# Masked attention phases: the normalisation moved ahead of the maximum, the output bank moved, TensorE's step reordered

### What is the reference?

```python
q = (Q @ Wq.T + bq).reshape(B, Sq, 16, 8).transpose(0, 2, 1, 3)
k = (K @ Wk.T + bk).reshape(B, Sk, 16, 8).transpose(0, 2, 1, 3)
v = (V @ Wv.T + bv).reshape(B, Sk, 16, 8).transpose(0, 2, 1, 3)
scores = einsum('bhqd,bhkd->bhqk', q, k) / sqrt(8) + mask
out = einsum('bhqk,bhkd->bhqd', softmax(scores), v)
x = x + out.transpose(0, 2, 1, 3).reshape(B, Sq, 128) @ Wo.T + bo
```

### What does the change do?

The output product goes to the start of bank 4, which the turned probabilities also use; so turning a tile's probabilities now waits until the output of two tiles before was added to x, and the scores no longer wait for an output, nor the output for the scores' reader. TensorE turns the attended tile after the probabilities and puts the output's matmuls at the end of its step, behind the attend matmuls. ScalarE copies the attended tile behind the large copy of the turned probabilities. VectorE normalises right behind the mask addition, ahead of the statistics and the maximum, and adds the output between the reciprocals and the division. No computation is added or left out.

```diff
-    out_bank = psum[:, 3, 256:256 + P]
+    out_bank = psum[:, 4, 0:P]
...
             def score(tile):
...
                 wait_tile(pe, scores_read, tile, 1)
-                wait_tile(pe, tile_done, tile, 4)
...
             def turn_probs(tile):
                 wait_tile(pe, probs_ready, tile)
                 wait_tile(pe, turned_kept, tile, 1)
+                wait_tile(pe, tile_done, tile, 2)
...
-            def put_out(tile, scored):
+            def put_out(tile):
                 wait_tile(pe, attended_kept, tile)
-                if scored:
-                    wait_tile(pe, scores_read, scored)
...
             def step(far, ahead, a, b, e, c, d):    # TensorE
                 if b:
                     score(b)
-                if d:
-                    turn_attended(d)
                 if a:
                     turn_inputs(a)
                 if c:
                     turn_probs(c)
+                if d:
+                    turn_attended(d)
                 if a:
                     project(a)
-                if d:
-                    put_out(d, b)
                 if c:
                     attend(c)
+                if d:
+                    put_out(d)
...
             def step(far, ahead, a, b, e, c, d):    # ScalarE
                 if e:
                     exponentials(e)
-                if d:
-                    keep_attended(d)
                 if a:
                     keep_inputs(a)
                 if c:
                     keep_turned(c)
+                if d:
+                    keep_attended(d)
                 if a:
                     keep_projected(a)
...
             def step(far, ahead, a, b, e, c, d):    # VectorE
                 if b:
                     take_scores(b)
+                if ahead:
+                    normalize(ahead)
                 if far:
                     statistics(far)
                 if b:
                     maxima(b)
                 if far:
                     moments(far)
+                    add_eps(far)
+                if c:
+                    invert_sums(c)
                 if d:
                     add_output(d)
-                if far:
-                    add_eps(far)
-                if ahead:
-                    normalize(ahead)
                 if c:
-                    invert_sums(c)
                     divide(c)
```

### Where does the old version spend its time?

The page is one execution under the profiler, slowest core; times in us unless marked ns, Lnnn a source line. Parts: engine busy times, 40 slices in busy tenths (PEclk is TensorE's granted clock), DMA queues, the critical chain, the costliest instruction groups (busy, mean ns, idle before and its releaser), DMA issues. The chain is left out here.

```text
span 4587.6 us, 90279 instructions
## 1 busy us (share of the span) xinstructions
PE 3135.2 (68%) x31020; PEld 2457.2 (54%) x31028; DVE 3048.9 (66%) x7665; ACT 2068.2 (45%) x4483; POOL 1948.3 (42%) x1853
## 2 busy tenths in 40 slices
PE   5997179999311138888888630795999299943895
PEld 3776056666211127777777630573777277732553
DVE  5997866666577757666667550124999699956555
ACT  3664045555243336665666410342666166611331
POOL 3554111111001126655666337453555255547442
PEclk9998589999555558888888855897999599955998
DMA  3000033333799012222222101224000000011225
GB/s 70 12 10 6 0 122 128 126 126 123 122 178 157 10 53 80 75 75 75 75 75 77 70 16 52 66 71 104 13 11 7 3 1 0 0 55 49 60 65 147
DMA packets 276071, 294.09 MB, mean 64 GB/s; under 512 B 40918, under 2 KB 227162, under 8 KB 275290
## 3 DMA queue, kind: packets, MB, share of 16 engines
q1 hardware_dynamic: 250842, 251.81, 22.2%
q0 software_dynamic: 16640, 34.37, 2.2%
q10 hardware_dynamic: 8320, 4.19, 0.3%
HBM read 133.14 MB, written 157.16 MB: 63 GB/s over the span
## 5 line engine op out<-in xcount | busy, mean ns | idle before, releaser
L1258 POOL TENSOR_TENSOR l1x_rstd<-l1x_var_eps,minus_half 128x1 f32<-128x1 f32 x64 | 37.0, 578 | 508.6 <-DVE l1x_var_eps L1458 508.6
L1773 DVE TENSOR_REDUCE l2x_negmax<-l2x_psum 128x16 f32<-128x1024 f32 x64 | 78.4, 1225 | 255.0 <-PE l2x_psum L1976 255.0
L1115 PE MATMUL l1f_psum<-ident_bf,l1f_hidden_ints 128*128 128x128 bf16 x256 | 30.2, 312 | 292.0 <-DVE l1f_hidden_ints L1060 292.0
L2876 POOL DMA_INDIRECT regions_out<-l3e_answers,l3e_answer_row x136 | 135.3, 995 | 160.5 <-DVE l3e_answers L3008 157.1
L1890 ACT COPY l2x_probs_T<-l2x_psum 128x512 f32<-128x512 f32 x128 | 68.8, 589 | 291.2 <-PE l2x_psum L1950 291.2
L1695 POOL TENSOR_TENSOR l2x_embedding<-l2x_relation 128x512 f32<-128x512 f32 x64 | 96.7, 1512 | 216.6 <-DVE l2x_relation L1799 216.6
L1115 PEld LDWEIGHTS l1f_psum<-ident_bf,l1f_hidden_ints 128*128 128x128 bf16 x256 | 26.0, 147 | 300.6 <-DVE l1f_hidden_ints L1060 300.6
L411 POOL TENSOR_TENSOR l3a_probs<-l3a_probs,l3a_negmax 128x1024 f32<-128x1024 f32 x64 | 121.6, 1900 | 152.7 <-DVE l3a_negmax L629 152.7
L411 POOL TENSOR_TENSOR l0x_probs<-l0x_probs,l0x_negmax 128x1024 f32<-128x1024 f32 x64 | 121.6, 1900 | 151.8 <-DVE l0x_negmax L629 151.8
L411 POOL TENSOR_TENSOR l3x_probs<-l3x_probs,l3x_negmax 128x1024 f32<-128x1024 f32 x64 | 121.6, 1900 | 151.5 <-DVE l3x_negmax L629 151.5
L2477 POOL DMA_INDIRECT rows_out<-l2f_answers,l2f_answer_row x128 | 122.5, 957 | 130.4 <-DVE l2f_answers L2575 83.1
(11 more groups left out here) (510 smaller groups left out, 11860.9 us busy)
## 6 DMA issues: line engine op xcount, KB each, us to landing
regions_in<-zeros SPq DMA_DIRECT2D x1, 33800.0 KB, 255.9
next_keys<-l1x_next_keys SPq DMA_DIRECT2D x64, 512.0 KB, 2.6
next_values<-l1x_next_values SPq DMA_DIRECT2D x64, 512.0 KB, 2.8
l2x_keys_T<-next_keys SPq DMA_DIRECT2D x64, 512.0 KB, 3.6
l2x_values<-next_values SPq DMA_DIRECT2D x64, 512.0 KB, 3.6
l3e_rows<-regions_in SPq DMA_DIRECT2D x136, 65.0 KB
rows_in<-zeros SPq DMA_DIRECT2D x1, 8320.0 KB, 59.5
l2f_rows<-rows_in SPq DMA_DIRECT2D x32, 260.0 KB, 2.7
```

The costliest lines, as they stand in the source:

```text
L1773: nc.vector.tensor_reduce(negmax[:, s, :].rearrange("p (b j) -> p b j", j=pairs), score_banks.rearrange("p b (j k) -> p b j k", k=SEQ), X, ...
L2876: pool.indirect_dma_start(rows_out[:, :], bass.IndirectOffsetOnAxis(answer_row[:, b, :], 0), answers[:, b, :], None).then_inc(answers_sent ...
```

### How long did it take before?

| | |
|---|---|
| time, median of 3 runs (lowest, highest) | 4588.52 us (4585.69, 4589.54) |
| the profiled execution: time, span | 4589.39 us, 4587.6 us |
| share of the span: PE, DVE, ACT, POOL | 68%, 66%, 45%, 42% |
| POOL's shift L411, one | 1.90 us (one starts at 253.92 us) |
| DVE's mask addition L617, one | 1.23 us |
| TensorE's granted clock in the middle of the three phases | 1.00 of full speed |

### Did it help?

Slower: a run takes 2.8% more time than it did.

The changed kernel takes 4716.75 us (median of 4, 4706.29 to 4719.80), the kernel before 4588.06 us (4585.69 to 4589.54). The ratio is 1.0277, 95% interval 1.0259 to 1.0295. The prediction was 4605 us with a range up to 4640 us, so the direction holds and the size does not.

The account below looks back on a forecast made before the run. VectorE, busy 97.46 of 100 us, was taken as the bound before, TensorE with its round trip to ScalarE after; +20 us in two phases and -3 us in the third sum to +17 us: 4605 us, range 4552 to 4640 us.

Parts of the forecast that it names:

- net +0.16 us a step in the two phases with context: The two masked attention phases with context: net +0.16 us a tile over 128 tiles, +20 us.
- the third phase: Third masked attention phase: one input transpose is missing, TensorE work about 0.15 us shorter; -0.05 us on 64 tiles, -3 us.
- The turn of the attended tile and the wait before it: TensorE ahead of the probabilities: 0.21 us wait and about 0.20 us turn both leave the path, -0.41 us.
- The output matmuls behind the attend matmuls: TensorE: output matmuls no longer fill the large copy's time but stand behind the attend matmuls, about +0.40 us.
- The longer way from the large copy to the attend matmuls: ScalarE to TensorE: attend waits for the attended tile's copy, 1.24 us instead of 1.07 us, +0.17 us.
- its 97.46 us busy of 100: VectorE in the three masked attention phases: sets the tile period of about 5.8 us, against TensorE's 94.75 us busy.
- place the end on TensorE afterwards: After the change, TensorE with its one round trip to ScalarE sets the end of the tile period instead of VectorE.
- figure of about 4.4 us: VectorE's demand per tile after the normalisation's move falls to about 4.4 us.
- The normalisation's own time: VectorE's normalisation behind the mask addition, where GpSimd waits for the maximum: 0.3 us instead of 1.77 us beside GpSimd's shift.

### Why the prediction had the direction right and the size wrong

**The main cause.** The changed kernel is 129 us slower because TensorE waits about 0.6 us in every step for ScalarE's copies before it can start the attend matmuls (the product of probabilities and values), and its granted clock then falls to 1.2 GHz in part of the steps: 0.90 to 0.91 on average in the first attention, 1.00 before. With two useless matmuls in that wait the clock is back at 1.00 and the kernel takes 4605.7 us instead of 4716.8 us. A step at full clock takes 5.93 us in both, so the two matmuls change nothing but the clock. Measured each against the kernel before on its own chip, the loss falls from 128.7 to 19.3 us: 109 us, 85% of it, came through the clock, and 19 us are what the new order costs at full clock.

**The wait itself was found, its terms less exactly.** The prediction said that ScalarE's copy of the attended tile, now behind the large copy of the turned probabilities, would hold the attend matmuls up, and that the output matmuls would no longer fill that time; net +0.16 us a step in the two phases with context. At full clock most steps of the changed kernel take 5.93 us against 5.80 us, +0.13 us; with the wait filled, the 63 steps of the first phase take 372.2 us against 364.3 us, +0.125 us each. For the third phase -0.05 us a step was predicted; with the wait filled it is 0.00 us. In all 17 us were predicted; the filled kernel is 19 us above the kernel before by the medians, and its three phases are 15 us longer in the profiled executions. That is close in part by luck, since the terms missed in opposite directions. The turn of the attended tile and the wait before it were to save 0.41 us ahead of the probabilities, and saved 0.47 us (from the scores to the first input's turn 0.61 us, 1.08 us before). The output matmuls behind the attend matmuls were to cost 0.40 us, and cost 0.30 us (256.81 to 258.92 us, from the attend matmuls to the two useless matmuls ahead of the scores; before, 253.88 to 255.69 us). The longer way from the large copy to the attend matmuls was put at 0.17 us, and is 0.25 us (1.32 us, 280.83 to 282.15 us, against 1.07 us). These three add up to +0.08 us; the rest of the +0.13 us lies in small shifts between the operations. The rows, first of the changed kernel, then of the kernel before:

```profile
280.83 1.01 ACT L551 COPY l0x_probs_T<-l0x_psum 128x1024 f32<-128x1024 f32 x1 [0.50 <-PE l0x_psum L475]
281.74 0.27 ACT L530 COPY l0x_attended_T<-l0x_psum 128x128 f32<-128x128 f32 x1
```

```profile
255.69 0.60 PE L458 MATMUL l0x_psum<-ones_bf 128*128 128x512 bf16 x2
...
255.90 0.52 DVE L663 RECIPROCAL l0x_recip<-l0x_psum 64x16 f32<-64x16 f32 x2
```

**The step that failed** is a term that the sum did not have: what the wait ahead of the attend matmuls costs through the clock, 109 us where nothing was put down. Every duration was taken from rows at full clock and added up, as if an idle stretch on TensorE cost only its own length. The kernel before already ran two useless matmuls ahead of the scores of each step, and kept a clock of 1.00 while TensorE was busy for 94.75 us of 100: whether more idle time would have a price beyond its length could have been asked. The range's upper end, 4640 us, left no room for it. Both levels stand in one trace of the changed kernel: most steps at full clock take 5.93 us, and the one whose clock fell took 7.48 us (251.44 to 258.92 us, from the useless matmuls of one step to those of the next). In the first attention 17 of the 49 steps between 100 and 420 us were such slow ones.

The Trainium skill's page "TensorE: Matmul & The Clock Gate", section "A second HAM failure mode: psum-queue depth-cycling", tells of another kernel, with bf16 matmuls of N = 512 that cycle through PSUM banks, where TensorE idled briefly and so often between groups of matmuls that its clock went to and fro between the two levels. This trace, of fp32 matmuls for the most part, shows the same pattern: 0.50 from 251.8 to 255.2 us, 1.00 before and after, with no idle stretch near it longer than the 0.58 to 0.66 us ahead of the attend matmuls.

**VectorE did not set the period alone.** The prediction read its 97.46 us busy of 100 as the bound. Moving the normalisation alone, in the kernel before, cut VectorE to 72.63 us of 100 and left the time where it was, 4587.16 against 4586.45 us. So a loop that does not hold the normalisation is 5.80 us long by itself: attend matmuls, the reciprocals and the division on VectorE (beside them the useless matmuls and the scores on TensorE), then the turn of the attended tile, the probabilities' turns, ScalarE's large copy, attend again. A row of the kernel before tells of it: the reciprocals start at 255.90 us, 0.04 us after the attend matmuls end (253.88 and 1.98 us); with the normalisation moved they start 0.03 us after them (279.22 us, after 277.21 and 1.98 us), so the attend matmuls held them up as much as VectorE did. The prediction did place the end on TensorE afterwards, so this did not spoil its sum. Nor did its figure of about 4.4 us for what VectorE has left to do in a step, which is too high: 97.46% of 5.80 us less the 1.47 us saved is 4.2 us, and 72.63 us of 100 is 4.2 us a step.

**The normalisation's own time was right.** 0.3 us was estimated and 0.34 us measured, against 1.75 us, because it no longer runs beside GpSimd's shift. The Trainium skill's page "SBUF — State Buffer", section "Who interferes with whom", has the reason: a VectorE instruction with two SBUF inputs contends with a GpSimd instruction that reads SBUF, and one of the two waits until the other is done. The trace of the kernel before agrees: the shift runs from 253.92 to 255.82 us, and the normalisation, which reads x and the reciprocal deviation from SBUF and starts second, from 254.20 to 255.97 us. Moved, it runs beside no GpSimd operation (281.59 us for 0.34 us; GpSimd's operations about it end at 280.92 us and start at 283.33 us).

**What stays open.** The experiments show that filling the wait restores the clock, and that a wait of 0.43 us, with the copy made early, lowers it only now and then (0.97 to 1.00). They don't tell whether the length of the single wait or TensorE's idle share of a step decides, nor whether the same fill at another place of the step would do; neither was tried. Why some stretches of several steps of the changed kernel keep full clock (269 to 296 us) with the same waits is open too. VectorE's new place for adding the output, between the reciprocals and the division, was not tried by itself; the trace of the changed kernel shows nothing waiting for it, as the division ends at 279.55 us and the attended tile's turn starts at 280.63 us, behind the probabilities' turns.

### What carries over to other kernels?

Before an operation that fills an engine's wait is moved away, ask what is left in that wait, and on TensorE price it twice: its length, and the clock it may cost for the matmuls after it; compare the granted clock of the changed stretch first when the same instructions take longer. An engine that is busy 97% of a stretch need not be the only bound: look for a loop of waits through the other engines with the same period before counting on its relief. Where an idle stretch can't be avoided, a few matmuls into a bank that is free anyway can be worth far more than they cost, here 109 us of the 129 us lost.

### What did the runs show of the hardware that was not expected?

A wait of mostly 0.58 us in a step of about 6 us took the granted clock from 1.00 to 0.90 on average; one of 0.43 us, with the rest of the step the same but for one turn and one copy, left it at 0.97 to 1.00; one of 0.15 us, with two more matmuls in the step, left it at 1.00. The fall does not follow the wait at once: the attend matmuls at the start of the disturbed step run at full clock, and so does what follows them until about 251.8 us, some 2.5 us after the wait before them ended (249.32 us), and the clock is back at 255.2 us while TensorE works without a pause.
